# Group norms folded into matrices and biases in the last layers, an early reload, gate stores on ScalarE, a product kept in PSUM

## What was changed

In the layers behind the gathers the group norm is no longer applied to the tiles. Its scale multiplies the rows of `wctx`, `wq`, the gate matrix and `ccen` once per image (`scale`, VectorE), and its shift goes through the same matrices by matrix products of one column (`fold`, TensorE) into biases; TensorE then reads the tiles of `xb` itself. For the last image twelve of the sixteen tiles are loaded from `x2`, and their statistics taken, during the last steps of gathers (`reload`); four are left for after them. The gate stores of the context stage are issued by ScalarE rather than by SyncE. In the ahead stages of images 1 to 3 the upper half of the normalised image is written by ScalarE rather than by VectorE. In close, the product with the gate stays in PSUM, and the addition of the residual reads it there.

```diff
--- before.py
+++ after.py
...
@@ -75,8 +76,8 @@
 AHEAD = (Stage(("conv_norm", "shift"), 1, 1, NORM), Stage(("conv",), 2, 3, 3, end=False),
          Stage(("conv",), 1, 2, 3, first=6), Stage(("table_norm", "shift"), 1, 1, NORM),
          Stage(("table", "offsets"), 4, 2, 5))
-BEHIND = (Stage(("context_norm",), 1, 1, NORM), Stage(("context",), 2, 4, 3), Stage(("depthwise",), 8, 1, 10),
-          Stage(("modulate",), 4, 2, 9), Stage(("operands_norm",), 1, 1, NORM), Stage(("operands",), 4, 2, 10),
+BEHIND = (Stage(("context_norm", "context_fold"), 1, 1, NORM), Stage(("context",), 2, 4, 3), Stage(("depthwise",), 8, 1, 10),
+          Stage(("modulate",), 4, 2, 9), Stage(("operands_norm", "operands_fold"), 1, 1, NORM), Stage(("operands",), 4, 2, 10),
           Stage(("triangle",), 2, 4, 6), Stage(("close",), 4, 2, 11))
 STEP = 14
 
@@ -90,7 +91,7 @@
         plan, alone = [(s, b - 1) for s in BEHIND], 3
     rest = PER - alone - sum(s.steps for s, _ in plan)
     assert rest >= 0
-    return plan + ([(Stage((), rest, 1, 1), b)] if rest else [])
+    return plan + ([(Stage(("reload",) if b == NB - 1 else (), rest, 1, 2), b)] if rest else [])
 
 
 def flight(b):
@@ -216,6 +217,12 @@
         stats = sb("stats", [P, TB, 6])
         gtmp = sb("gtmp", [P, 5])
         gn = sb("gn", [P, 2])
+        scaled = sb("scaled", [P, 2, P])
+        gws = sb("gws", [P, 8])
+        moved_by = sb("moved_by", [P, 3])
+        S = {"wctx": scaled[:, 0, :], "wq": scaled[:, 1, :], "ccen": scaled[:, 0, :]}
+        b_ctx2, b_q2, b_gate2 = (moved_by[:, i:i + 1] for i in range(3))
+        b_cen = b_ctx2
 
 
         off = sb("off", [P, ROWS, NOFF])
@@ -267,16 +274,16 @@
         ent, xa = twice(G, 8, 2, CG), twice(4, W + 1)
         oc, ot = carve(TILE), carve(8 * NOFF)
         at[0] = behind_xb
-        xc, cs, gs = (several(4, TILE) for _ in range(3))
+        cs, gs = (several(4, TILE) for _ in range(2))
         at[0] = behind_xb
         band = [twice(QC * k, P) for k in TAPS]
         gates = carve(4, W)
         cin = [twice(QC, CW) for _ in range(3)]
         c3, mix, part_, rsum, glob = twice(QC, W), twice(QC, W), twice(QC, W), twice(QC), twice(QC)
         at[0] = behind_xb
-        xm, qs, ca, xo, sq, lg, rs, ym = (several(4, TILE) for _ in range(8))
+        res, qs, ca, xo, sq, lg, rs, ym = (several(4, TILE) for _ in range(8))
         sa, sg, sB = qs, ca, xo
-        ss, gt, lin, res = qs, ca, xo, xm
+        ss, gt = qs, ca
         at[0] = behind_xb
         ta, tb, aT, so = (several(4, QC, W) for _ in range(4))
 
...
@@ -519,11 +526,26 @@
                                      rows[:, :, FIRST[l]:FIRST[l] + k, ds(TOEP - H - p, H)])\
                             .then_inc(bands_out[l], 16)
 
+                def load_tiles(b, first, n):
+                    sp.dma_start(xb[:, ds(first * TILE, n * TILE)], x2[:, ds(W + b * IMG + first * TILE, n * TILE)])\
+                        .then_inc(xb_in, 16)
+
                 def context_norm(b, i):
                     yield 0
 
-                    sp.wait_ge(x2_out, 16 * min((b + 1) * PER + 1, STEPS + 1))
-                    load_xb(x2[:, W + b * IMG:W + (b + 1) * IMG])
+                    if b < NB - 1:
+                        sp.wait_ge(x2_out, 16 * ((b + 1) * PER + 1))
+                        load_xb(x2[:, W + b * IMG:W + (b + 1) * IMG])
+                    else:
+                        sp.wait_ge(x2_out, 16 * (STEPS + 1))
+                        load_tiles(b, 4 * EARLY, TB - 4 * EARLY)
+
+                def reload_begin(b):
+                    sp.wait_ge(x2_out, 16 * (b * PER + 8 * EARLY + 1))
+
+                def reload(b, i):
+                    yield 0
+                    load_tiles(b, 4 * i, 4)
 
                 def context(b, i):
                     yield 2
@@ -533,9 +555,6 @@
                         sp.wait_ge(ctx_s, n + 1 + flight(b))
                         for par in range(2):
                             sp.dma_start(planes(ctxd, b, t, par), half(cs[u], par)).then_inc(cx_out[u], 16)
-                        sp.wait_ge(gate_s, n + 2)
-                        for par in range(2):
-                            sp.dma_start(planes(gated, b, t, par), half(gs[u], par, 4)).then_inc(cx_out[u], 16)
 
                 def context_end(b, parts):
                     for u in range(flight(b)):
...
@@ -697,6 +716,11 @@
                                                  xt(t + TB // 4 * q, slice(0, C)), ACT.Identity,
                                                  scale=gn[0:C, 0:1], bias=gn[0:C, 1:2])\
                                 .then_inc(lower, 1)
+                            if b:
+                                nc.scalar.activation(xn[C:P, ds(4 * t + TB * q + 1, 4), 1:W + 1],
+                                                     xt(t + TB // 4 * q, slice(C, P)), ACT.Identity,
+                                                     scale=gn[C:P, 0:1], bias=gn[C:P, 1:2])\
+                                    .then_inc(upper, 1)
 
                 def shift_part(b, i):
                     yield 3
@@ -727,16 +751,17 @@
                             .then_inc(off_b, 1)
 
                 def context(b, i):
-                    yield 0
-                    for u in range(flight(b)):
-                        act.wait_ge(gate_p, b * TB + flight(b) * i + u + 1)
-                        normalise(flight(b) * i + u, xc[u]).then_inc(cx_normed, 1)
                     yield 2
                     for u in range(flight(b)):
                         act.wait_ge(gate_p, b * TB + flight(b) * i + u + 1 + flight(b))
                         act.wait_ge(cx_out[u], 64 * round_of(b, i, u) + 1)
-                        nc.scalar.activation(gs[u][0:8, :], banks[2 * u + 1][0:8, :], ACT.Identity, bias=b_gate)\
+                        nc.scalar.activation(gs[u][0:8, :], banks[2 * u + 1][0:8, :], ACT.Identity,
+                                             bias=b_gate2[0:8, :])\
                             .then_inc(gate_s, 1)
+                        act.wait_ge(gate_s, b * TB + flight(b) * i + u + 2)
+                        for par in range(2):
+                            act.dma_start(planes(gated, b, flight(b) * i + u, par), half(gs[u], par, 4))\
+                                .then_inc(cx_out[u], 16)
 
                 def depthwise(b, i):
                     j = b * IT + i
@@ -775,15 +800,11 @@
 
                 def modulate(b, i):
                     n = lambda u: b * TB + flight(b) * i + u
-                    yield 0
-                    for u in range(flight(b)):
-                        act.wait_ge(q_p, n(u) + 1)
-                        normalise(flight(b) * i + u, xm[u]).then_inc(m_normed, 1)
                     yield 2
                     for u in range(flight(b)):
                         act.wait_ge(q_p, n(u) + 1 + flight(b))
                         act.wait_ge(xo_s, n(u) + 1)
-                        nc.scalar.activation(qs[u], banks[2 * u], ACT.Identity, bias=V["b_q"]).then_inc(q_s, 1)
+                        nc.scalar.activation(qs[u], banks[2 * u], ACT.Identity, bias=b_q2).then_inc(q_s, 1)
                     yield 4
                     for u in range(flight(b)):
                         act.wait_ge(m_cen_p, n(u) + 1)
@@ -794,15 +815,11 @@
 
                 def operands(b, i):
                     n = lambda u: b * TB + flight(b) * i + u
-                    yield 0
-                    for u in range(flight(b)):
-                        act.wait_ge(t_cen_p, n(u) + 1)
-                        normalise(flight(b) * i + u, xm[u]).then_inc(t_normed, 1)
                     yield 2
                     for u in range(flight(b)):
                         act.wait_ge(t_cen_p, n(u) + 1 + flight(b))
                         act.wait_ge(t_var_p, n(u) + 1)
-                        nc.scalar.activation(sq[u], banks[2 * u], ACT.Square).then_inc(t_sq_s, 1)
+                        nc.scalar.activation(sq[u], banks[2 * u], ACT.Square, bias=b_cen).then_inc(t_sq_s, 1)
                     yield 4
                     ln_and_exp(b)
                     roots(n, flight(b), eps[:, 0:1], t_var_p, t_lg_s, t_y_s, t_rs_s)
@@ -887,6 +904,16 @@
                     yield 14
                     pe.wait_ge(gn_done, norms[0])
 
+                def fold(*pairs):
+
+                    def flow(b, i):
+                        yield 12
+                        pe.wait_ge(gn_done, norms[0])
+                        for k, (m, w) in enumerate(pairs):
+                            ins = mm(PB[2][0:m, k:k + 1], w, gn[:, 1:2])
+                        ins.then_inc(shift_p, 1)
+                    return flow
+
                 def shift_end():
                     shifts[0] += TB
                     pe.wait_ge(lower, shifts[0])
@@ -951,11 +978,11 @@
                     yield 1
                     for u in range(flight(b)):
                         n = b * TB + flight(b) * i + u
-                        pe.wait_ge(cx_normed, n + 1)
+                        t = flight(b) * i + u
```

(89 more changed lines are left out.)

## The program it belongs to

```python
x = x + _L0_conv_ref(_gn(x), ...)   # 3x3 convolution, then a 64x64 matrix
x = x + _L1_conv_ref(_gn(x), ...)   # deformable: offsets by a 3x3 convolution, bilinear samples, depthwise, pointwise
x = x + _L2_conv_ref(_gn(x), ...)   # focal modulation
x = x + _L3_conv_ref(_gn(x), ...)   # triangle product
...
def _gn(v, G=32, eps=1e-05):
    g = v.reshape(B_, H_, W_, G, C_ // G)
    m = jnp.mean(g, axis=(1, 2, 4), keepdims=True)
    s = jnp.var(g, axis=(1, 2, 4), keepdims=True)
    return ((g - m) / jnp.sqrt(s + eps)).reshape(v.shape)
...
def _L2_conv_ref(x, Wf, bf, k0, k1, k2, Wh, bh, gamma, beta, Wp, bp):
    y = jnp.einsum('bhwc,cd->bhwd', x, Wf) + bf
    q, ctx, gates = y[..., :C], y[..., C:2 * C], y[..., 2 * C:]
    ctx_all = jnp.zeros_like(ctx)
    for l, k in enumerate((k0, k1, k2)):
        ctx = gelu(dwconv_same(ctx, k))
        ctx_all = ctx_all + ctx * gates[..., l:l + 1]
    ctx_global = gelu(jnp.mean(ctx, axis=(1, 2), keepdims=True))
    ctx_all = ctx_all + ctx_global * gates[..., FOCAL_LEVEL:]
    x_out = q * (jnp.einsum('bhwc,cd->bhwd', ctx_all, Wh) + bh)
    return jnp.einsum('bhwc,cd->bhwd', layernorm(x_out) * gamma + beta, Wp) + bp
...
def _L3_conv_ref(z, ...):
    zn = _layernorm(z, ln1_w, ln1_b)
    a, b, g = (jax.nn.sigmoid(jnp.einsum('bijc,dc->bijd', zn, w)) for w in (Wa, Wb, Wg))
    sum_k = jnp.einsum('bikc,bkjc->bijc', a, b)
    return g * jnp.einsum('bijc,dc->bijd', _layernorm(sum_k, ln2_w, ln2_b), Wf)
```

## Baseline

| | us |
|---|---|
| time, median of 3 (lowest to highest) | 12462.38 (12461.91 to 12466.63) |
| profiled execution's own time | 12463.64 |
| its span | 12461.8 |
| POOL busy | 8778.9 (70%) |
| PE busy / PE weight loads | 7846.2 (63%) / 6368.5 (51%) |
| DVE busy | 5216.6 (42%) |
| ACT busy | 1688.1 (14%) |
| first and last gather start | 211.1 and 11772.9 |

### One profiled run, no edit

The page is one execution under the profiler, slowest core; times in us unless marked ns, Lnnn a source line. Parts: engine busy times, 40 slices in busy tenths (PEclk is TensorE's granted clock), DMA queues, the critical chain, the costliest instruction groups (busy, mean ns, idle before and its releaser), DMA issues.

```text
span 12461.8 us, 134594 instructions
## 1 busy us (share of the span) xinstructions
PE 7846.2 (63%) x46082; PEld 6368.5 (51%) x46082; DVE 5216.6 (42%) x6202; ACT 1688.1 (14%) x2917; POOL 8778.9 (70%) x9269
## 2 busy tenths in 40 slices
PE   5776667666467765554467765555457776655487
PEld 3554555555456644544456754444446754444373
DVE  3344444443444443343344444344344444344333
ACT  1001101010011112110011112210011111310025
POOL 3777777777777777777777777777777777777500
PEclk8887778777678877776677877776678887777698
DMA  2333333333244323432234422332235432342274
GB/s 85 103 86 99 111 88 108 106 95 99 72 124 170 118 67 81 113 94 59 70 99 170 141 72 71 106 101 68 56 82 172 141 97 64 95 112 79 62 247 128
DMA packets 916735, 1280.87 MB, mean 103 GB/s; under 512 B 185384, under 2 KB 698088, under 8 KB 899112
## 3 DMA queue, kind: packets, MB, share of 16 engines
q0 software_dynamic: 294912, 604.57, 18.8%
q1 hardware_dynamic: 544808, 623.07, 15.3%
q10 hardware_dynamic: 76800, 50.34, 1.3%
HBM read 1082.07 MB, written 258.08 MB: 108 GB/s over the span
## 4 chain that ended last, share of the span: by engine, by line
POOL 68%; issue 23%; PE 3%; DVE 2%; DMA 1%; SPq 1%; ACT 1%; POOLq 0%; PEld 0%; ACTq 0%; DVEq 0%; PEldq 0%
POOL gat L451 68%; PE stage L974 2%; PE stage L877 1%; DVE srow L1417 1%; DMA gat<-table,idx 0%; DVE gat L1410 0%; PE acc L877 0%; DMA room<-b_d 0%; PEld acc L1081 0%; SPq L535 0%; POOLq L449 0%; DMA off<-offs 0%; PE pt L877 0%; PE acc L1081 0%; PE stage L929 0%
## 5 line engine op out<-in xcount | busy, mean ns | idle before, releaser
L451 POOL DMA_INDIRECT gat<-table,idx x9216 | 8754.4, 950 | 2978.2 <-issue 2801.3
L1081 PE MATMUL acc<-stt,wk 128*128 128x128 f32 (+1 forms) x30600 | 4372.0, 308 | 227.8 <-ACT stt L852 227.8
L1081 PEld LDWEIGHTS acc<-stt,wk 128*128 128x128 f32 (+1 forms) x30600 | 4221.4, 221 | 540.8 <-ACT stt L852 336.8
L1070 PE MATMUL pt<-mat,srow 128*128 128x128 f32 x2048 | 509.7, 396 | 3730.8 <-DVE srow L1417 3730.2
L1070 PEld LDWEIGHTS pt<-mat,srow 128*128 128x128 f32 x2048 | 329.3, 197 | 3934.4 <-DVE srow L1417 3924.5
L1386 DVE COPY idx<-idxn 128x18 uint32<-128x18 uint32 x512 | 97.3, 190 | 5305.8 <-DMA gat<-table,idx 5297.8
L1417 DVE TENSOR_REDUCE srow<-gat 128x576 f32<-128x2304 f32 x512 | 2081.0, 4064 | 0.3
L1410 DVE TENSOR_TENSOR gat<-gat,wtb 128x2304 f32<-128x2304 f32 x512 | 1306.1, 2551 | 62.5 <-DMA gat<-table,idx 62.5
L877 PE MATMUL stage<-room,mat 128*128 128x512 f32 (+1 forms) x1696 | 1011.1, 728 | 352.4 <-DVE room L1291 75.4
L852 ACT ACTIVATE stt<-pt 128x512 f32<-128x512 f32 x512 | 305.6, 597 | 5977.8 <-PE pt L1070 5973.4
L974 PE MATMUL stage<-room 128*128 128x128 f32 x7680 | 888.3, 278 | 22.4 <-DMA room<-toep 19.6
(11 more groups left out here) (172 smaller groups left out, 3721.0 us busy)
## 6 DMA issues: line engine op xcount, KB each, us to landing
gat<-table,idx POOLq DMA_INDIRECT x9216
room<-toep SPq DMA_DIRECT2D x64, 1792.0 KB, 18.6
room<-toep SPq DMA_DIRECT2D x64, 1280.0 KB, 11.7
room<-toep SPq DMA_DIRECT2D x64, 768.0 KB
table<-room SPq DMA_DIRECT2D x64, 512.0 KB, 2.9
toep<-in_taps SPq DMA_DIRECT2D x128, 224.0 KB
toep<-in_taps SPq DMA_DIRECT2D x128, 160.0 KB
room<-in_x SPq DMA_DIRECT2D x4, 4096.0 KB, 14.3
```

The lines of the kernel that those rows point to most:

```text
L451: nc.gpsimd.indirect_dma_start(gat[r][:, k % K9 * G + k // K9, :], None, table[b].rearrange("(n e) -> n e", e=PAIR), bass.IndirectOffsetOn ...
L1070: ins = nc.tensor.transpose(pt[:, m, :], srow[r % 2][:, m * P:(m + 1) * P], M["ident"])
L1081: ins = nc.tensor.matmul(acc[a][:, 0:W], wk[0:kk, m, dx, block_at * C:block_at * C + P], stt[s][0:kk, m, dx:dx + W], start=start and m == ...
```

## Forecast, written ahead of the run

Gathers on POOL were taken to set the time up to 11773 us, so only the last image behind them counted. Its terms, 16 + 12 + 8 + 3.5 - 1 = 38.5 us less, gave 12424 us, range 12405 to 12441.

## On the chip

The edit hardly moved the run time (-0.49%).

| | before | after |
|---|---|---|
| time, median (lowest to highest), us | 12461.91 (12461.71 to 12466.63) | 12404.73 (12399.33 to 12405.61) |
| span of the profiled execution, us | 12461.8 | 12397.5 |
| first to last gather start, us (raw times of the trace) | 11561.8 | 11537.1 |
| last gather start to the end, us | 689.0 | 649.7 |
| POOL busy, us | 8778.9 | 8754.3 |

Ratio 0.9951, 95% interval 0.994 to 0.9963: 57.2 us less by the medians. The profiled execution of the kernel after was the fastest of its five, 5.4 us under their median, and that of the kernel before (12463.64 us) lay 1.7 us over its median, so the spans differ by 64.3 us: 24.7 us lie between the first and the last gather, 39.2 us behind the last gather, 0.4 us in the prologue.

A forecast was written before the change was run, and what follows sets the result against it.

The forecast's parts named there:

- The strongest way to the other side: Gathers: moved work slows each of the 9,216 by 10 ns through contention, adding 92 us and giving 12516 us; slower 0.04.
- The tail: Last image alone, some 685 us behind the last gather: the only stretch expected to change, by 38.5 us less.
- Early reload: Last image's reload: with four tiles left, VectorE's data wait falls from 14.31 to 5.5 us, statistics 9.59 to 2.4; 16 us less.
- Context: Context stage: without gate stores SyncE no longer ends last, TensorE does and loses its 1.47 us wait per group; 12 us less.
- the fold: Folds put small products and additions in place of the first normalisation: 0 to 1 us more per norm, +1 us in all.
- Modulate: Modulate stage of the last image: its normalising is hidden better than that of operands; 3.5 us less.
- Operands: Operands stage: TensorE starts at once; about 2.3 us less at each of three group changes, 1 us at the first, 8 us.
- Depthwise: Depthwise stage behind the last gather: stays as it was.
- Triangle and close: Behind the last gather: both stay, close since its squares already queue behind output stores that wait for the residuals.

## Afterwards

### Why the prediction was wrong

The prediction was 12424 us, a gain of 38 us with a range down to 12405 us; measured were 12404.73 us, a gain of 57 us, 0.3 us beyond that end. The direction was right, the size was not. Of the 64.3 us between the two profiled executions 39.2 lie behind the last gather, where 38.5 were forecast, and 24.7 between the first and the last gather, where nothing was.

**The main cause of what was missed: the gathers themselves became shorter.** The prediction said that up to the last gather nothing would move, since POOL waited only 3 us for VectorE. From the first to the last gather the time fell from 11561.8 to 11537.1 us, 24.7 us. Two parts of the change did it. With the upper half of the normalised image put back on VectorE alone, the stretch grew by 12.2 us; with close alone put back to reading both inputs from SBUF, by 10.2 us; and the kernel before with only these two parts lost 22.6 us there and 22.7 us of its time (12438.66 against 12461.38 us).
**The strongest way to the other side**, moved work that slows each of the 9,216 gathers by 10 ns and so adds 92 us, had the right place and the wrong sign: the mean went from 950 to 947 ns.

**The tail was forecast at 38.5 us less and fell by 39.2 us** (689.0 to 649.7) in the profiled executions. That the sums agree is luck: the terms missed in both directions. How the tail divides is read from the traces; no run took out the early reload, the gate stores or the folds alone.
- Early reload, 16 us forecast: 13.9 us measured up to the end of the norm. The transfer of four tiles was waited for 6.90 us, not 5.5.
- Context, 12 us forecast less the fold: 8.6 us. SyncE's stores ran on for 9.5 us behind TensorE's last product before; after, TensorE did become what ends the stage. Its standstill ahead of the depthwise stage fell from 19.6 to 11.7 us. A group of four tiles went from 9.6 to 9.0 us only, as TensorE kept a wait of 0.86 us for ScalarE (1.47 before).
- Modulate, 3.5 us forecast: 0.0 us. A group takes 18.2 us in both kernels; the normalisations were hidden already.
- Operands, 8 us forecast with 1 us for the fold against it: 13.4 us. This term was mis-sized. A period of a group went from 23.5 to 19.2 us; three of them make 12.9 of the 13.4 us. The prediction counted the standstill of TensorE before each group and took part of it as given back; but the standstill had also let the granted clock fall. Behind the first standstill the clock was 0.53, near the 1.2 GHz level, and four matmuls took 3.53 us; without the standstill it was 1.00, the 2.4 GHz level, and they took 1.88 us. Behind the other two standstills the clock was 0.59 and 0.66.
- Depthwise 0.0 us, as forecast. Triangle and close 3.3 us less, where nothing was forecast; a run with the same code behind the last gather took 4.1 us more there (131.4 against 127.3), so this isn't shown to come from the change.

The medians differ by 57.2 us and the profiled executions by 64.3 us. The profiled execution after was the fastest of five; where the others lose their few microseconds isn't shown. If the gathers gained 24.7 us there as well, the tail fell by some 32 us by the medians, and not by 39.

### What to carry to other kernels

An engine that sets the pace can be slowed without ever waiting: compare the mean of its instructions with their median and longest, and look at what the neighbour runs beside the long ones. Where GpSimd gathers set the time, look for runs of VectorE's SBUF-only operations beside lengthened gathers, and try an operand from PSUM or the work on an idle ScalarE; judge by the gathers' durations, since one long operation with two SBUF inputs left them alone here. Where a fold removes a standstill of TensorE, count also the matmuls behind it, if their granted clock shows that they ran slower.

### What was not expected of the hardware

- Single gathers of 0.94 us grew to 2.96 us beside a run of writes of VectorE (64 partitions x 512) that themselves took 0.57 us each (median); nothing of it stood among the waits.
- 48 additions of 0.68 us with both inputs in SBUF cost the gathers 4.2 us when they stood apart and 8.6 us when they stood in pairs, while multiplications of 2.56 us with both inputs in SBUF left 557 gathers beside them at a median of 944 ns.
- The depthwise steps still hold 33 us of lengthened gathers in the kernel after, beside VectorE's multiplications and additions that read and write SBUF; the change did not touch them.
- A standstill of TensorE of 3.00 us was followed by a granted clock of 0.53 in the matmuls behind it (0.59 and 0.66 behind the next two).
